# Graph network in fp32 on one core: edge sorting joined with the first layer, 16-bit one-hots with interleaved positions, and masks moved from VectorE to ScalarE

## Chip, cores and metric

One core of a Trainium2 chip runs the whole program in one launch. The metric is the device time of the kernel in microseconds, the median of several runs. The engines are named as in the profile: PE is TensorE, DVE is VectorE, ACT is ScalarE, POOL is GpSimd, and SP is the SyncE queue that issues most DMAs.

## What is computed

The reference runs four residual layers on 3125 nodes of 256 features:

```python
edge_index = jnp.stack([src, dst])
x = x + _L0_gnn_ref(_layernorm(x), edge_index, weight, attn_l, attn_r)
x = x + _L0_ffn_ref(_layernorm(x)[None], W_gat, att_src, att_dst, ..., W1, b1, W2, b2, L0_ffn_edge_index)[0]
x = x + _L1_gnn_ref(_layernorm(x), edge_weight, L1_gnn_weight, src, dst, edge_type_8)
x = x + _L1_ffn_ref(_layernorm(x)[None], Wg, bg, W1, b1, W2, b2)[0]
```

The first layer is an attention over the two ends of node i's edge (a gather of 3125 rows for each end). The second is a mixture of four experts whose scores come from a graph attention over 32768 edges: per destination node a softmax over its edges. The third is a relation network: 50000 edges, each adding a row of `h @ weight[type]` of its source node, times a weight, to its destination node, then relu. The fourth is a top-2 mixture of eight experts.

Both edge lists are sorted on the chip by destination. The list of 50000 (CC = 392 edges per partition) is brought into blocks of 128 destination nodes (NB = 25 blocks) for the third layer. The list of 32768 (CB = 256 edges per partition) is sorted fully by destination, and its source numbers are brought into that order, for the second layer's softmax.

## The kernel before

The program is written by engine, with semaphores by hand. Each engine works through its own list in order, so an instruction that waits holds all behind it.

**Head and first layer.** SP loads X, the attention weights, then the four lists of the 50000 edges (`edges_in_c`, L411 to 414; each as one DMA of 127 partitions and one of the rest), the ends of the first layer's edges, and small parameters. DVE forms the attention columns (L1401, L1402), the layer norm's statistics (L1344 to 1365), and for each of NT = 26 tiles of nodes a normed tile (L1371). PE transposes (L952, L953) and multiplies (L969), ACT copies and stores to `tab_val` (L659 to 684). When all tiles are done comes `bucket_places` on DVE with `bucket_counts` on PE: 25 block one-hots of 392 values (L1178), 28 products that count edges per block (L921), block starts (L1181 to 1189), then for each block two products (L934, L935), a scan (L1196) and a settlement (L1200); four PSUM bank pairs let PE be ahead. A product and a reduction over all blocks (L1217, L1219) and four small operations give each edge's place, and `places` is signalled after L1223. POOL gathers `tab_val` and `tab_left` for 25 tiles as soon as those tables are stored, and DVE mixes them (L1416 to 1429) together with the score tiles.

**Scatters.** POOL scatters the edge records one column of 128 records at a time (L574), 392 in all, in four batches c1 to c4 of 128, 112, 56 and 96, placed in its order between other work: gathers of the first layer, c1, the starts (25, L583), c2, the source gathers (256, L590), c3, the sums (25, L596), c4, and the relation gathers (416, L608). The starts wait for `segments_known`, the source gathers for `src_known`, the sums for `sums_out`. SP waits for all of c4 ahead of the stores of tile NT − 3 of the relation products, then loads `sorted_c` (L484), and goes on storing (L487). The relation gathers wait for all these stores.

**Sorting of the 32768 edges** (`edge_places`, on DVE from L1234, on PE from L860, on ACT from L731). First loop, 32 groups of 8 columns: DVE forms a one-hot of each edge's lane, 8 × 128 values (L1245), PE multiplies it with the one-hot of the block (L865) to count, ACT copies the counts (L734, a scattered write). Then a prefix scan over 6400 counts (L1257) and its parts (L1267, L1268). Second loop, 32 + 6 steps: the lane one-hot again (L1245), PE turns it (L888), ACT copies it (L742), PE compares every pair of the column's edges (L896), DVE multiplies with the mask `before` so that only earlier edges of the same lane count (`masked`, L1292), PE looks up the prefix and adds the earlier edges (L879, L880), DVE picks the block's value (L1299, L1302), and after each fourth group splits the position (L1309 to 1312). Six groups later DVE forms a one-hot of the position's lane (L1319) and of its unit (L1321, 8 × 256 values), ACT multiplies the first with the source number (L749, eight operations a group), and PE brings the numbers into order (L904). `src_known` is signalled after L1340. The first mixture's experts follow on PE.

All of the one-hots have one operand in SBUF and the other, the numbers 0 to 255 in fp32, in PSUM:

```python
tt(hot_lane[g % 2], lane_b[:, g * 8:g * 8 + 8].unsqueeze(2).to_broadcast([P, 8, P]),
   ps[7][:, 0:P].unsqueeze(1).to_broadcast([P, 8, P]), ALU.is_equal).then_inc(s("hot_lanes"), 1)
```

Of the kernel before, what the change touches and what calls it, by code (L numbers as in the profile page):

```python
# [32 lines left out]
def graph_layers(nc, x, src, dst, etype, eweight, w_gat, attn_l, attn_r, w_score, att_src, att_dst, b_gat, ln_gamma,  # L33
# [41 lines left out]
    with ExitStack() as ctx:  # L75
# [54 lines left out]
        split_f = sb("split_f", [P, 2, 32])  # L130
        pad_rec = sb("pad_rec", [P, 32, ROW])
        adm5 = sb("adm5", [P, NT, SH + 1])
# [86 lines left out]
        chosen_pre = part(SAME + 8 * P, 8, 2 * NB)  # L219
        LANES = SAME + 8 * P + 16 * NB  # L220
        lane_b = part(LANES, CB, dt=BF16)
# [3 lines left out]

        def ring(base, at, a, b, dt):
            flat = base.rearrange("p a b -> p (a b)")[:, at:at + a * b // 2]
            return flat.bitcast(dt).rearrange("p (a b) -> p a b", b=b)
        hot_lane = [ring(got[:], u * 4 * P, 8, P, BF16) for u in range(2)]
        hot_turn = [ring(got[:], (2 + u) * 4 * P, 8, P, BF16) for u in range(2)]  # L230
        place_lane = [ring(pay[:], u * 4 * P, 8, P, F16) for u in range(2)]
        place_val = [ring(pay[:], (2 + u) * 4 * P, 8, P, F16) for u in range(2)]
        place_unit = [ring(pay[:], (4 + 2 * u) * 4 * P, 8, 2 * P, F16) for u in range(2)]
# [119 lines left out]
        STAGES = [("val", BIG_TILES * 2, 32, NB), ("c1", 16, 16, 128), ("start", 16, 16, NB), ("c2", 16, 16, 112), ("src", 16, 16, CB),  # L353
                  ("c3", 16, 16, 56), ("sum", 16, 16, NB), ("c4", 16, 16, CC - 296), ("rel", 16, 16, TC)]
# [35 lines left out]
        def _(sp):  # L390
            sp.wait_ge(s("filled"), 1)
            sp.dma_start(X[:, 0:FULL, :], x[0:FULL * P, :].rearrange("(t p) d -> p t d", p=P)).then_inc(s("x_in"), 16)
# [17 lines left out]
            full, rest = EC // CC, EC % CC  # L410
            ohv, cnt, pk, di, si, ti, addr, wi = parts  # L411
            for o, i in ((di, dst), (si, src), (ti, etype), (wi, eweight)):
                sp.dma_start(o[0:full, :], i[0:full * CC].rearrange("(p c) -> p c", c=CC)).then_inc(s("edges_in_c"), 16)
                sp.dma_start(o[full:full + 1, 0:rest], i[full * CC:EC].rearrange("(o c) -> o c", o=1)).then_inc(s("edges_in_c"), 16)
# [226 lines left out]
        def _(act):  # L641
# [102 lines left out]
            def place_values(x):  # L744
# [3 lines left out]
                for q in range(8):  # L748
                    a = act.activation(place_val[x % 2][:, q, :], place_lane[x % 2][:, q, :], ACT.Copy, scale=src_mid[:, x * 8 + q:x * 8 + q + 1])  # L749
# [1120 lines left out]
```

## Time and profile before

| what | value |
|---|---|
| median of 3 runs | 2401.79 us (2400.41 to 2402.71) |
| the profiled execution, its own time | 2397.6 us |
| its span in the trace | 2395.7 us |
| PE busy | 1757.2 us, 73% |
| DVE busy | 1165.1 us, 49% |
| POOL busy | 1325.1 us, 55% |
| ACT busy | 498.0 us, 21% |

The profile shows one execution. Busy shares are averages over stages that have different limits, so they are read by stretch of time. The granted clock of PE stands as a share of full speed: 1.00 is 2.4 GHz, 0.50 is 1.2 GHz. Where an instruction is followed by the next of its engine before its own duration is over, the two overlap, and the distance of their starts is what one costs.

### The profile page before, as it was taken

Reading aid. Unit: us, or ns where it says so; the run is one execution under the profiler, and the core shown is the slowest. Engines: PE = TensorE matmul, PEld = TensorE weight load, DVE = VectorE, ACT = ScalarE, POOL = GpSimd, SP = SyncE. Lnnn points to the kernel's source line nnn. Section 1 sums busy time; section 2 is a strip of 40 time slices with the busy share of each in tenths; the row PEclk is TensorE's granted clock in tenths of the full one; section 3 lists DMA queues with packets and bytes.
Section 4 is the critical chain, followed back from the end, with each engine's and each line's share of the span. In section 5 each row is a group of like instructions: output and inputs, shape, how many; then the busy total and the mean of one; then the engine's idle time right before and its main releaser. Section 6 shows DMA issues by size and latency. Waiting matters only on the chain.

```text
span 2395.7 us, 27572 instructions
## 1 busy us (share of the span) xinstructions
PE 1757.2 (73%) x7112; PEld 1176.2 (49%) x7112; DVE 1165.1 (49%) x2333; ACT 498.0 (21%) x1128; POOL 1325.1 (55%) x1312
## 2 busy tenths in 40 slices
PE   2722315556999999007998899888986299999996
PEld 2302314443687877003443343333335188888886
DVE  3397799998411111825554666666655711111110
ACT  1202434555222221001220000000001032333222
POOL 0116787777777777567504777777770033333332
PEclk9755556665999999558997655655565599999998
DMA  3401000001122221055634333333335256676664
GB/s 99 106 11 35 7 1 3 3 3 49 30 59 52 59 53 48 21 161 165 219 145 134 105 105 105 105 105 105 105 102 131 81 162 189 189 201 191 200 188 132
DMA packets 200588, 237.45 MB, mean 99 GB/s; under 512 B 65189, under 2 KB 161130, under 8 KB 200202
## 3 DMA queue, kind: packets, MB, share of 16 engines
q1 hardware_dynamic: 123722, 141.22, 18.5%
q0 software_dynamic: 56592, 78.82, 14.8%
q10 hardware_dynamic: 20208, 16.62, 2.2%
q8 instruction: 29, 0.48, 0.1%
q14 instruction: 37, 0.30, 0.0%
HBM read 167.19 MB, written 68.25 MB: 98 GB/s over the span
## 4 chain that ended last, share of the span: by engine, by line
PE 46%; DVE 24%; POOL 13%; issue 8%; DMA 6%; ACT 1%; DVEq 0%; SPq 0%; ACTq 0%; POOLq 0%
POOL arena L608 12%; PE psum L1116 9%; PE psum L1128 9%; PE psum L1054 7%; PE psum L962 7%; PE psum L1042 6%; DMA arena<-tab_rel,arena 3%; DVE pay L1321 3%; DVE got L1245 3%; PE psum L1082 2%; DVE arena L1292 2%; DVE arena L1480 2%; PE psum L969 1%; DMA tab_val<-rows 1%; DVE pay L1319 1%
## 5 line engine op out<-in xcount | busy, mean ns | idle before, releaser
L608 POOL DMA_INDIRECT arena<-tab_rel,arena x416 | 393.2, 945 | 225.2 <-issue 108.1
L1082 PE MATMUL psum<-arena,hot 128*128 128x256 f32 x832 | 456.6, 658 | 74.8 <-DMA arena<-tab_rel,arena 51.6
L574 POOL DMA_INDIRECT rec_c<-arena x392 | 421.4, 1075 | 119.5 <-issue 119.5
L1082 PEld LDWEIGHTS psum<-arena,hot 128*128 128x128 f32 x832 | 196.4, 292 | 335.2 <-DVE hot L1526 151.5
L590 POOL DMA_INDIRECT pay<-tab_src,src_sorted x256 | 243.3, 951 | 78.0 <-issue 78.0
L1526 DVE TENSOR_SCALAR hot<-psum,arena 128x128 f32<-128x128 f32 x416 | 170.2, 410 | 183.8 <-PE psum L1082 175.0
L630 POOL DMA_INDIRECT acc_out<-arena,slot_ids x64 | 101.9, 1592 | 283.2 <-DVE arena L1840 184.2
L1116 PE MATMUL psum<-arena 128*128 128x256 f32 x1024 | 228.8, 382 | 0.8 <-ACT arena L836 0.8
L1128 PE MATMUL psum<-arena 128*128 128x256 f32 x1024 | 226.3, 379 | 0.0
L1837 DVE TENSOR_TENSOR arena<-psum,arena 128x256 f32<-128x256 f32 x64 | 27.2, 424 | 376.7 <-PE psum L1128 376.7
L1116 PEld LDWEIGHTS psum<-arena 128*128 128x128 f32 x1024 | 196.3, 192 | 28.2 <-ACT arena L836 1.2
L1128 PEld LDWEIGHTS psum<-arena 128*128 128x128 f32 x1024 | 192.2, 190 | 24.8
L1547 DVE TENSOR_TENSOR arena<-arena,psum 128x256 f32 x416 | 171.7, 413 | 32.5 <-issue 26.3
L844 ACT ACTIVATE arena<-psum,arena 128x256 f32<-128x256 f32 x256 | 121.1, 473 | 308.3 <-PE psum L1116 308.2
L962 PE MATMUL psum<-arena,xTs 128*128 128x512 f32 x416 | 184.0, 596 | 0.0
L1520 DVE TENSOR_TENSOR arena<-psum,b 128x256 f32<-128x256 f32 x100 | 42.4, 424 | 287.2 <-PE psum L1054 287.2
L1042 PE MATMUL psum<-arena 128*128 (+1 forms) x640 | 178.3, 438 | 0.6 <-DVEq L1505 0.6
L1054 PE MATMUL psum<-arena 128*128 128x256 f32 x800 | 176.1, 379 | 0.8 <-DVE arena L1520 0.7
L1054 PEld LDWEIGHTS psum<-arena 128*128 128x128 f32 x800 | 151.9, 190 | 24.1 <-issue 1.1
L1042 PEld LDWEIGHTS psum<-arena 128*128 128x128 f32 x640 | 123.2, 193 | 50.4 <-issue 2.6
L620 POOL DMA_INDIRECT arena<-tab_tok,slot_ids x64 | 63.7, 996 | 129.8 <-DVEq L1823 110.2
L776 ACT ACTIVATE arena<-psum,b 128x320 f32<-128x320 f32 x160 | 84.1, 527 | 243.8 <-PE psum L1042 243.8
(349 smaller groups left out, 1966.4 us busy)
## 6 DMA issues: line engine op xcount, KB each, us to landing
arena<-in_L_ffn_W SPq DMA_DIRECT2D x64, 1024.0 KB, 5.5
tab_rel<-arena SPq DMA_DIRECT2D x104, 256.0 KB, 2.1
tab_y<-arena ACTq DMA_DIRECT2D x20, 640.0 KB, 3.4
arena<-tab_y SPq DMA_DIRECT2D x20, 640.0 KB, 9.0
arena<-tab_rel,arena POOLq DMA_INDIRECT x416, 2.7
rec_c<-arena POOLq DMA_INDIRECT x392, 2.1
arena<-in_L_ffn_W SPq DMA_DIRECT2D x8, 512.0 KB, 5.4
pay<-tab_src,src_sorted POOLq DMA_INDIRECT x256, 2.4
```

What stands on the lines that cost most here:

```text
L574: pool.indirect_dma_start(rec_c, bass.IndirectOffsetOnAxis(ap=pk[:, c, 3:4].bitcast(I32), axis=0), pk[:, c, :], None).then_inc(slot, 16)
L590: pool.indirect_dma_start(pay[:, c, :], None, tab_src, bass.IndirectOffsetOnAxis(ap=src_sorted[:, c:c + 1], axis=0)).then_inc(slot, 16)
L608: pool.indirect_dma_start(rel_rows[:, j % 16, :], None, tab_rel, bass.IndirectOffsetOnAxis(ap=index_rel[:, j:j + 1], axis=0)).then_inc(slo ...
L844: act.activation(hid[u][:, f, :], ps[1 + f % 4][:, 0:MP], ACT.Gelu, bias=mb1[u][:, f:f + 1]).then_inc(s("gelu_done"), 1)
L962: mm = pe.matmul(ps[2 + q][:, :], xTs[:, u, kt, :], wrel[:, kt, q * 512:(q + 1) * 512], start=(kt == 0), stop=(kt == KT - 1))
L1042: mm = pe.matmul(ps[(f * 2 + half) % 4][:, 0:HALF], w1v[0][u][:, kt, f * P:(f + 1) * P], XT[:, kt, bass.ds(g * GT + half * HALF, HALF)], s ...
L1054: mm = pe.matmul(ps[4 + a % 4][:, 0:D], hT[p][:, f, a * P:(a + 1) * P], w2v[0][u][:, f, :], start=(f == 0), stop=(f == F0 - 1))
L1082: pe.matmul(ps[q % 4][:, 0:D], hot[:, q % 4, :], rel_rows[:, w * 8 + q, :], start=True, stop=True).then_inc(s("rel_spread"), 1)
L1116: mm = pe.matmul(ps[1 + f % 4][:, 0:MP], w1v[1][u][:, k, f * P:(f + 1) * P], tokT[u][:, k, :], start=(k == 0), stop=(k == KT - 1))
L1128: mm = pe.matmul(y, hid[u][:, f, b * P:(b + 1) * P], w2v[1][u][:, f, :], start=(f == 0), stop=(f == F1 - 1))
L1526: tsc(hot[:, r, :], ps[7][:, 0:P], rec_sb[:, bass.ds(j, 1), 1], rec_sb[:, bass.ds(j, 1), 2] if weighted else None, ALU.is_equal, *([ALU.mu ...
L1547: tt(av, av, ps[r][:, 0:W], ALU.add).then_inc(s(f"{key}_added"), 1)
```

## The change

- **Head.** The destination list is loaded first, by `load_edges`, with its own semaphore `dst_in_c`; every edge list is loaded as 112 partitions, 15 partitions and the rest. DVE forms the block one-hots and the block starts (`bucket_hots`, `bucket_starts`) ahead of the attention weights and the layer norm; PE's `bucket_counts` comes ahead of the first layer.
- **First layer.** The counts, scan and settlement of each block (`block_counts`, `block_scan`, `block_settle`) are put between the tiles of the first layer, two PSUM bank pairs instead of four. DVE's and PE's loops are written out. `bucket_places` is what is left, behind the tiles; the two operations that need the sources, types and weights are at its end.
- **Batches of scatters.** c1 to c4 have 80, 80, 48 and 184 scatters.
- **One-hots.** Four edges' values stand side by side in memory (position-major, groups of 4), in 16 bits; the numbers 0 to 255, each four times, are in SBUF in fp16 (`iota_quad`). PE and ACT read the one-hots at every fourth element.
- **Mask.** PE adds the mask matrix `before` to the comparison in PSUM, and ACT forms relu(sum − 1) in place of DVE's product. ACT's list per step is now: two copies, two masks, then the eight products of one-hot and source number, which stay on ACT.
- **Look-up.** The two halves of the prefix are added in PSUM by a further product, so DVE picks from 200 values instead of 400.

```diff
-        for key, n in (("c1", 128), ("c2", 112), ("c3", 56), ("c4", CC - 296)):
+        for key, n in (("c1", 80), ("c2", 80), ("c3", 48), ("c4", CC - 208)):
...
+            even = full // 16 * 16
+            def load_edges(o, i, landed_on):
+                sp.dma_start(o[0:even, :], i[0:even * CC].rearrange("(p c) -> p c", c=CC)).then_inc(s(landed_on), 16)
+                sp.dma_start(o[even:full, :], i[even * CC:full * CC].rearrange("(p c) -> p c", c=CC)).then_inc(s(landed_on), 16)
+                sp.dma_start(o[full:full + 1, 0:rest], i[full * CC:EC].rearrange("(o c) -> o c", o=1)).then_inc(s(landed_on), 16)
+            load_edges(di, dst, "dst_in_c")
...
+            def masked(g):
+                for half in range(2):
+                    act.wait_ge(s("same_mm"), g * 2 + half + 1)
+                    act.activation(same[g % 2][:, half * 4:half * 4 + 4, :], ps[2 + half].rearrange("p (q l) -> p q l", q=4), ACT.Relu,
+                                   bias=neg_one[:, 0:1]).then_inc(s("same_ready"), 1)
             for g in range(CB // 8 + 6):
                 if g < CB // 8:
                     turned(g)
+                    masked(g)
                 if g >= 6:
                     place_values(g - 6)
...
-                        pe.matmul(o[:, q * 2 * NB:(q + 1) * 2 * NB], hot_turn[g % 2][:, q, :], pre_parts[:, g * 8 + q, :], start=True, stop=False)
-                        mm = pe.matmul(o[:, (q * 2 + 1) * NB:(q + 1) * 2 * NB], same[g % 2][:, q, :], hot_blk[:, g * 8 + q, :], start=False, stop=True)
+                        pe.matmul(o, hot_turn[g % 2][:, q, :], pre_parts[:, c, 0:NB], start=True, stop=False)
+                        pe.matmul(o, hot_turn[g % 2][:, q, :], pre_parts[:, c, NB:2 * NB], start=False, stop=False)
+                        mm = pe.matmul(o, same[g % 2][:, q, :], hot_blk[:, c, :], start=False, stop=True)
...
                 def compare(g):
                     for half in range(2):
+                        pe.matmul(ps[2 + half].rearrange("p (q l) -> p q l", q=4), ident_b[:], before[:].unsqueeze(1).to_broadcast([P, 4, P]),
+                                  start=True, stop=False)
                         pe.wait_ge(s("turn_kept"), g * 2 + half + 1)
...
+            def block_counts(n):
+                o = parts[0][:, n, :]
+                if n == 1:
+                    pe.wait_ge(s("totals_read"), 1)
+                if n >= 2:
+                    pe.wait_ge(s("placed"), n - 1)
+                pe.matmul(ps[4 + n % 2 * 2][:, 0:CC], ones_b[:], o, start=True, stop=True)
+                pe.matmul(ps[5 + n % 2 * 2][:, 0:CC], upto[:], o, start=True, stop=True).then_inc(s("block_sums"), 1)
...
-            tiles("val", wg_sb)
+            for t in range(NT):
+                if t + 1 < NT:
+                    val_turn(t + 1)
+                if t + 1 < NB:
+                    block_counts(t + 1)
+                val_product(t)
...
+                def four_each(numbers, n):
+                    return numbers.rearrange("p (h r) -> p h r", r=4).unsqueeze(2).to_broadcast([P, 2, n, 4])
                 def lanes_of(g):
-                    tt(hot_lane[g % 2], lane_b[:, g * 8:g * 8 + 8].unsqueeze(2).to_broadcast([P, 8, P]),
-                       ps[7][:, 0:P].unsqueeze(1).to_broadcast([P, 8, P]), ALU.is_equal).then_inc(s("hot_lanes"), 1)
+                    tt(hot_lane[g % 2], four_each(lane_b[:, g * 8:g * 8 + 8], P),
+                       iota_quad[:, 0:P, :].unsqueeze(1).to_broadcast([P, 2, P, 4]), ALU.is_equal).then_inc(s("hot_lanes"), 1)
...
+                if k == "val":
+                    for t in range(NT):
+                        if t + 2 < NT:
+                            norm(t + 2, t % 2, False)
+                        if t < NB:
+                            block_scan(t)
+                        if t > 0:
+                            block_settle(t - 1)
...
+            bucket_hots()
+            bucket_starts()
             dve.wait_ge(s("x_in"), 32)
```

## Rows read from the trace of the kernel before

**Rows 1.** The chain that ended last, in order of time: start us, us, what.

```profile
150.44 10.38 DVE arena L1217
...
279.16 36.29 DVE got L1245 x32
...
575.98 2.45 ACT pay L749 x8
...
953.95 3.98 DMA tab_y<-arena
```

**Rows 2.** Busy time of each engine in three stretches.

```profile
core 0: us, PE busy (x) PEld busy (x) DVE busy (x) ACT busy (x) POOL busy (x), PEclk, DMA share, GB/s
0.00:35.00 35.00, 0.00 (x0) 0.00 (x0) 16.89 (x54) 1.60 (x2) 3.79 (x20) 1.00 0.36 118
35.00:90.00 55.00, 38.82 (x137) 27.61 (x138) 10.99 (x28) 17.62 (x67) 0.00 (x0) 0.84 0.54 123
352.00:580.00 228.00, 128.99 (x1280) 95.03 (x1280) 222.14 (x258) 112.56 (x320) 172.98 (x181) 0.64 0.05 10
```

**Rows 3.** The timeline of SP's queue: start us, us, queue and line, what.

```profile
3.87 0.46 SPq L392 DMA_DIRECT2D X<-in_x  x1
...
1260.33 0.32 SPq L484 DMA_DIRECT2D arena<-rec_c  x1
```

**Rows 4.** The timeline of DVE in the head; in brackets the idle time before.

```profile
18.75 0.42 DVE L1401 TENSOR_TENSOR arena<-wg_sb,ar_b 128x256 f32<-128x256 f32 x1 [12.73 <-DMA wg_sb<-in_L_gnn_weight]
...
35.06 0.74 DVE L1371 TENSOR_SCALAR xn<-X,mean,rstd 128x256 f32<-128x256 f32 x2
...
93.63 5.97 DVE L1178 TENSOR_SCALAR arena<-arena,iota_blk 128x392 bf16 x25 [0.34 <-DVE arena L1174]
113.38 0.52 DVE L1181 TENSOR_REDUCE bnum<-psum 128x25 f32<-128x350 f32 x1 [13.78 <-PE psum L921]
...
115.38 1.84 DVE L1196 TENSOR_TENSOR_SCAN arena<-psum,bz 128x392 f32<-128x392 f32 x2
...
179.83 0.86 DVE L1223 SCALAR_TENSOR_TENSOR arena<-arena 128x392 int32<-128x392 int32 x1
```

**Rows 5.** Groups of instructions over the span: busy us, mean ns, idle before.

```profile
L590 POOL DMA_INDIRECT pay<-tab_src,src_sorted x256 | 243.3, 951 | 78.0 <-issue 78.0
...
L742 ACT CAST got<-psum 128x512 bf16<-128x512 f32 x64 | 34.4, 589 | 93.4 <-PE psum L888 93.4
L734 ACT CAST arena<-psum 128x200 bf16<-128x200 f32 x32 | 33.5, 1048 | 16.9 <-PE psum L865 14.4
...
L934 PE MATMUL psum<-arena,ones_b 128*128 (+1 forms) x25 | 12.4, 495 | 13.9 <-DVE arena L1200 13.9
...
L1426 DVE TENSOR_TENSOR arena<-got,share 128x1280 f32<-128x1280 f32 x5 | 7.5, 1491 | 0.2
```

**Rows 6.** The timeline of DVE in the second loop of the edge sorting.

```profile
384.94 1.21 DVE L1245 TENSOR_TENSOR got<-arena,psum 128x1024 bf16<-128x1024 bf16 x1
386.07 1.28 DVE L1292 TENSOR_TENSOR arena<-psum,before 128x512 bf16<-128x512 f32 x2
...
389.48 2.28 DVE L1321 TENSOR_TENSOR pay<-split_f,psum 128x2048 f16<-128x2048 f32 x1
391.68 1.21 DVE L1245 TENSOR_TENSOR got<-arena,psum 128x1024 bf16<-128x1024 bf16 x1
...
580.40 0.42 DVE L1340 TENSOR_SCALAR src_sorted<-psum 128x256 int32<-128x256 f32 x1 [2.26 <-PE psum L904]
```

**Rows 7.** The timeline of POOL: scatters, first sum gather, last of c4, first relation gather.

```profile
229.37 1.00 POOL L574 DMA_INDIRECT rec_c<-arena  x1 [0.30 <-issue]
...
317.96 13.43 POOL L574 DMA_INDIRECT rec_c<-arena  x1 [0.30 <-issue]
...
1025.49 0.98 POOL L596 DMA_INDIRECT arena<-tab_sum,seg_end  x1 [30.57 <-DMA tab_sum<-arena]
...
1183.44 0.96 POOL L574 DMA_INDIRECT rec_c<-arena  x1 [0.30 <-issue]
...
1283.23 0.99 POOL L608 DMA_INDIRECT arena<-tab_rel,arena  x1 [98.83 <-DMA tab_rel<-arena]
```

More of the change, by code:

```diff
@@ L409, in _ @@
                 sp.dma_start(o, i, allow_slow_non_contiguous=True).then_inc(s("attn_in"), 16)
[L410 to L414, printed above, removed]
+            for o, i in ((si, src), (ti, etype), (wi, eweight)):
+                load_edges(o, i, "edges_in_c")
             for c, v in ((0, dst), (1, src)):
@@ L887, in turn @@
                         for q in range(4):
-                            mm = pe.matmul(ps[half][:, q * P:(q + 1) * P], hot_lane[g % 2][:, half * 4 + q, :], ident_b[:], start=True, stop=True)
+                            mm = pe.matmul(ps[half][:, q * P:(q + 1) * P], hot_lane[g % 2][:, half, :, q], ident_b[:], start=True, stop=True)
                         mm.then_inc(s("turn_mm"), 1)
@@ L895, in compare @@
                             h = hot_turn[g % 2][:, half * 4 + q, :]
-                            mm = pe.matmul(ps[2 + half][:, q * P:(q + 1) * P], h, h, start=True, stop=True)
+                            mm = pe.matmul(ps[2 + half][:, q * P:(q + 1) * P], h, h, start=False, stop=(q == 3))
                         mm.then_inc(s("same_mm"), 1)
@@ L987, in tiles, with val_turn, val_product @@
                 both(NT // 2 - 1, False, True)
-            pe.wait_ge(s("attn_weights"), 1)
-            tiles("val", wg_sb)
+            bucket_counts()
+            def val_turn(t):
+                pe.wait_ge(s("xn_val"), t + 1)
+                if t >= 2:
+                    pe.wait_ge(s("xT_val"), t - 1)
+                for k2 in range(KT):
+                    mm = pe.transpose(ps[t % 2][:, k2 * P:(k2 + 1) * P], xn[:, t % 2, k2 * P:(k2 + 1) * P], ident[:])
+                mm.then_inc(s("tp_val"), 1)
+            def val_product(t):
+                pe.wait_ge(s("xT_val"), t + 1)
+                if t >= 2:
+                    pe.wait_ge(s("val_copied"), t - 1)
+                    pe.wait_ge(s("left_copied"), t - 1)
+                for kt in range(KT):
+                    mm = pe.matmul(ps[2 + t % 2][:, 0:D + 2 * HEADS], xTs[:, t % 2, kt, :], wg_sb[:, kt, :], start=(kt == 0), stop=(kt == KT - 1))
+                mm.then_inc(s("prod_val"), 1)
+            block_counts(0)
+            val_turn(0)
+            pe.wait_ge(s("attn_weights"), 1)
+            for t in range(NT):
[4 more added lines that the diff above has]
+                val_product(t)
             pe.wait_ge(s("val_copied"), NT)
-            bucket_counts()
             pe.wait_ge(s("placed"), NB)
@@ L1157, in _ @@
             dve.sem_inc(s("filled"), 1)
+            ch(dve.memset(neg_one[:], -1.0))
             ch(dve.memset(pad_rec[:], 0.0))
@@ L1285, in edge_places @@
                 dve.sem_inc(s("segments_known"), 1)
-                def masked(g):
-                    for half in range(2):
-                        dve.wait_ge(s("same_mm"), g * 2 + half + 1)
-                        if g >= 2 and half == 0:
-                            dve.wait_ge(s("pos_mm"), g - 1)
-                        tt(same[g % 2][:, half * 4:half * 4 + 4, :], ps[2 + half].rearrange("p (q l) -> p q l", q=4),
-                           before[:].unsqueeze(1).to_broadcast([P, 4, P]), ALU.mult).then_inc(s("same_ready"), 1)
                 def placed(g):
@@ L1329, in edge_places @@
                         lanes_of(g)
-                    if 0 < g <= groups:
-                        masked(g - 1)
                     if 1 < g < groups + 2:
@@ L1390, in layer_norm @@
                 norm(1, 1, True)
-                both(0, True, False)
-                with dve.Fori(1, NT // 2 - 1) as i:
-                    both(i, False, False)
-                both(NT // 2 - 1, False, True)
+                if k == "val":
[6 more added lines that the diff above has]
+                            block_settle(t - 1)
+                else:
+                    both(0, True, False)
+                    with dve.Fori(1, NT // 2 - 1) as i:
+                        both(i, False, False)
+                    both(NT // 2 - 1, False, True)
+            bucket_hots()
+            bucket_starts()
             dve.wait_ge(s("x_in"), 32)
```

117 lines of the change are left out of this document (49 added, 68 removed).

## The prediction

> **What bounds the kernel now.** I read the chain that ended last first, in order of time. It is VectorE (DVE) work for most of the time up to 580 us, then TensorE (PE) work of the first mixture of experts up to 954 us, then scans, the relation products, the gathers and the second mixture [rows 1]. The change touches the part before 580 us and the lengths of the POOL scatter batches, so everything after 580 us should shift as a block, except where a batch comes late. The stretches of time [rows 2] show the same: in 352 to 580 us DVE is busy 222.1 of 228.0 us, POOL 173.0, PE 129.0 at a mean clock of 0.64, ACT 112.6. PE's clock stands at 1.00 in the first 35 us, though PE does nothing there, and at 0.84 in the first layer's tiles. The DVE timeline of the head [rows 4] shows what stands one behind the other: the attention weights from 18.75 us, the first tile's norm at 35.06, block one-hots at 93.63 (5.97 us), a wait of 13.78 us for PE's 28 count products, then 25 scans and settlements up to 150.44 [rows 1], a product and a reduction, and the places at 179.83 + 0.86 = 180.7 us.
>
> **Part 1, head and first layer.** The destination list is loaded first and in even pieces. SP issues its first DMA at 3.87 us, in 0.46 [rows 3]; after three of them I let the list be there at 7.5 (an estimate; a us more would cost a us). Four preparing operations of about 0.5 us and the 25 one-hots (5.97 us [rows 4]) end at 16. The 28 count products took 13.78 us at the low clock, 0.49 each; the clock is 1.00 at that time of the run [rows 2], so bounds are 4 and 14 us, and I take 10, since a loop's own overhead doesn't go with the clock. The block starts take 2.0 (113.38 to 115.38 [rows 4]). That is 28. Then the unchanged 16.3 us from the weights to the first norm (18.75 to 35.06 [rows 4]): first norm at 44.5 instead of 35.1. It costs 9.5 us.
>
> The 26 tiles took 55 us [rows 2], 2.1 each. The scans took (150.44 − 115.4)/25 = 1.40 us a block. Joined, a block's two count products wait for the settlement two blocks before, and the scan waits for them: 1.40 plus PE's answer. At the low clock one such product is 0.5 us [rows 5], so the answer is 0.6 to 1.0. DVE's norm (0.4) lies inside that wait. PE has per tile 38.8/26 = 1.5 us [rows 2] plus the pair, so 1.9 at the high clock, 3.2 at the low. Period: between 2.05 and 3.2, I take 2.3, as the clock was mostly high there: 60 us. What is queued behind PE's wait is the tile's own product and ACT's copies; it is inside the 2.3. Even loads and an earlier start leave fewer loads beside the tile stores, which I count only as absence of further loss. Last settlement at 104.5.
>
> The product, the reduction and the four small operations take 30.2 (150.44 to 180.7), and the two that moved behind them 1.4: places at 136.2 instead of 180.7. **Gain 44.5** (20 to 57). POOL's first ten gathers start some 15 us after the last tile, at about 120, and end five of them before 136, so the mixing starts then and its unchanged 88 us follow.
>
> **Part 2, set-up and first counting loop.** A new copy of 1024 values from PSUM costs 1.2. The 32 one-hots took 36.3 us [rows 1], 1.13 each. If DVE halves them, ACT's copy of 1048 ns [rows 5] bounds: 33.6. **Gain 1.4 net.**
>
> **Part 3, main loop.** A DVE period is 391.68 − 384.94 = 6.74 us [rows 6]. Removed: the two masks, 1.28 [rows 6]. The product and reduction behind the look-up work on 200 values instead of 400: −0.4. The one-hots (1.21 and the same again for 128 lanes, 2.28 for 256 units) go from an element a cycle to two if 16-bit operands help. The only 16-bit one-source operation here does 392 values in 0.239 us [rows 4], 0.61 ns a value; at that 1024 take 0.62 and 2048 take 1.25. So DVE comes to about 3.5 us; unaided, 5.3.
>
> ACT then sets the period. Per group: two copies of 589 ns that overlap to 1.07 us, the two masks, now the same shape, another 1.07, and eight products of one-hot and source number, 2.45 [rows 1, 5]: 4.6. ACT is in order, so the mask stands between the copies and the eight products and waits for PE's comparison of the copies just made: 0.4 to 1.1 exposed. I take 5.1. PE's work was 129.0 us for 32 groups [rows 2], 4.0 each at clock 0.64. Added are eight more 25-column products (0.3) and twice 512 columns (0.4 to 0.9): 4.7 at the old mix of clocks, near 4.3 if the clock is high and 5.7 if low.
>
> The loop: six groups without placing at 3.3, 26 at 5.1, six of placing alone at 2.5 (ACT's 2.45), end 2.8: 170 us against 228.0 (352 to 580 [rows 2]; it ends at 580.40 [rows 6]). **Gain 58** (28 to 70). So src_sorted comes 104 us earlier, at 476.5.
>
> **Part 4, POOL.** POOL's scatters start at 229.37 [rows 7], 44.5 earlier after the change: 185. A POOL operation is 0.95 + 0.30 = 1.26 us [rows 5]. 80 of them end at 286, plus what the prefix scan costs: one scatter took 13.43 us beside it [rows 7], the five after it were stretched too: 310. Then 25 starts and 80 scatters, 133 us. The new one-hots read two SBUF operands, where the old ones read one from PSUM. That is what the prefix scan does, and a POOL operation waited it out. With three such DVE operations a period POOL loses some 1.0 us in 5.1: 160 us, end at 470, before src_known at 476. Cover of the 256 gathers (321 us, end 798): the mixture of experts, which ended at 954 [rows 1] and now at 850. Even at half POOL's pace they would end by 840. So POOL's slowdown costs nothing here.
>
> The batch c4 is another matter. It grows from 96 to 184 scatters, 88 × 1.26 = 111 us, and it can't start before the sums are out (1025.49 [rows 7]). It ended at 1183.44 + 0.96. Shifted by 104 and 111 longer it ends, landed, at about 1194. SP asks for it ahead of tile 23's stores, at 1260.33 [rows 3], now 1156. SP is in order: all stores of tiles 23 to 25, and DVE's copy of the index, queue behind the wait. So SP stands for 38 us. Of the 22.9 us between that point and the first relation gather (1283.23 [rows 7]) some 11 to 12 are PE work that goes on during the wait; left are the sorted load, two tiles' stores and the last copies. **Loss 27** (15 to 38). Before, c4 was done 76 us ahead of need.
>
> **Sum.** 44.5 + 1.4 + 58 − 27 = 77. The profiled execution took 2397.6 us (span 2395.7), giving 2320.6; the median of the runs is 4.2 above it: **2325 us**.
>
> **Rivals.**
> 1. PE's clock stays low and PE sets both joined stages. For it: mean clock 0.64 in the loop [rows 2]. Against: PE at its limit is busy throughout, and it was at a high clock in busy stages. Tiles at 3.2 (+23), loop at about 6.2 a group (+29): one of them gives about 2352, both 2377. Chance 0.17.
> 2. The one-hots gain nothing: the 16-bit change doesn't do what it says. DVE sets 5.5 a group, and the counting loop stays: +12, 2338. Chance 0.07.
> 3. DVE waits for POOL in each two-operand one-hot, up to 0.95 us each, three a group: DVE 3.5 + 2.9 = 6.4 in 26 groups, +34, 2359. Against: the five mixing products on two SBUF operands beside POOL's gathers kept a mean of 1491 ns for 1280 values [rows 5], no stretch. Chance 0.05.
> The Trainium skill ("SBUF — State Buffer", Who interferes with whom) has this rule: an instruction with two SBUF inputs contends with a GpSimd instruction that reads SBUF, and issue order decides who blocks. By it DVE too could block; POOL's 13.43 us agrees with one half, the 1491 ns don't show the other.
> 4. Slower: ACT reads the one-hots at every fourth element. The bound is ACT's scattered write: 200 values in 1048 ns, where 512 contiguous ones take 589 [rows 5] and 200 would take some 330; extra 3.6 ns a value. On 128 values that is +0.46 us each, +3.65 a group: 8.75 us, loop 287 instead of 170: 2442. It decides from the point where the eight take 2.4 us more (77/32), 0.30 us each. Against: that row writes 512 bytes apart, this reads 8 bytes apart. Chance 0.06.
> The Trainium skill ("SBUF — State Buffer", Door 1: The DMA port swizzle) says that 16-byte lines need two hits each, which 8-byte steps give; by that there is no penalty and the sum stands. No row here shows an 8-byte step.
>
> **Numbers.** Forecast 0.60, rival 1 0.17, 2 0.07, 3 0.05, 4 0.06, and 0.05 for a larger gain (no late c4, tiles at 2.05). Range 2296 to 2377. 0.2% (5 us) is about what a measurement can tell. Faster 0.92, same 0.01, slower 0.07: only rival 4, or several losses at once, reach the time of before.
>
> **What would show it.** Right: first norm near 44 us, places near 136, loop period near 5.1 us with ACT rarely idle and its masks waiting on PE, src_sorted near 476, POOL scatters of more than 0.96 us in the loop, SP's sorted load near 1194 with POOL's first relation gather some 35 us behind where the shift alone would put it. Wrong: DVE one-hots still at 1.2 us; ACT's eight products over 2.45 us; PE busy all of the loop at half clock; the src gathers ending after the experts; or c4 done before SP asks.

## The result, and the profile after

The changed kernel takes **2300.91 us** (median of four runs, 2299.56 to 2301.28), the kernel before 2401.1 us (2398.27 to 2402.71). The ratio is 0.9583, with a 95% interval of 0.9566 to 0.9600. The profiled span is 2299.5 us, against 2395.7 before: 96.2 us less. Line numbers from here on are those of the changed kernel; in rows of an experiment they can differ from it by a few.

The timeline of DVE in the head and the first layer: start us, us, line, what, and in brackets the idle time before it and who ended it.

```profile
6.72 0.52 DVE L1208 TENSOR_SCALAR arena<-arena 128x392 int32<-128x392 int32 x1 [0.71 <-DMA arena<-in_dst]
8.94 5.87 DVE L1213 TENSOR_SCALAR arena<-arena,iota_blk 128x392 bf16<-128x392 bf16 x25
28.60 0.53 DVE L1218 TENSOR_REDUCE bnum<-psum 128x25 f32<-128x350 f32 x1 [13.79 <-PE psum L942]
46.93 0.73 DVE L1393 TENSOR_SCALAR xn<-X,mean,rstd 128x256 f32<-128x256 f32 x2
...
54.13 0.97 DVE L1233 TENSOR_TENSOR_SCAN arena<-psum,bz 128x392 f32<-128x392 f32 x1 [0.27 <-PE psum L956]
55.03 0.60 DVE L1237 SCALAR_TENSOR_TENSOR arena<-arena,badj,psum 128x392 f32<-128x392 f32 x1
55.54 0.41 DVE L1393 TENSOR_SCALAR xn<-X,mean,rstd 128x256 f32<-128x256 f32 x1
56.22 0.97 DVE L1233 TENSOR_TENSOR_SCAN arena<-psum,bz 128x392 f32<-128x392 f32 x1 [0.28 <-PE psum L956]
...
100.03 10.37 DVE L1242 TENSOR_TENSOR arena<-arena 128x9800 f32<-128x9800 f32 x1
...
131.25 0.53 DVE L1251 COPY arena<-arena 128x392 f32<-128x392 f32 x1
132.12 0.18 DVE L1449 TENSOR_TENSOR share<-left,got 128x20 f32<-128x20 f32 x1 [0.34 <-DVE arena L1251]
```

The first norm is 11.9 us later than before (46.93 against 35.06 [rows 4]), and a tile with its block takes 56.22 − 54.13 = 2.09 us. The product that stood at 150.44 [rows 1] stands at 100.03, the places are done at 131.8 instead of 180.7.

The same timeline in the first counting loop and in the main loop:

```profile
235.73 0.69 DVE L1277 TENSOR_TENSOR got<-arena,iota_quad 128x1024 bf16<-128x1024 f16 x1 [0.21 <-PE psum L883]
236.63 0.74 DVE L1277 TENSOR_TENSOR got<-arena,iota_quad 128x1024 bf16<-128x1024 f16 x1 [0.21 <-PE psum L883]
...
387.92 0.70 DVE L1343 TENSOR_TENSOR pay<-split_f,iota_quad 128x1024 f16<-128x1024 f16 x1 [0.23 <-PE psum L925]
388.53 1.22 DVE L1345 TENSOR_TENSOR pay<-split_f,iota_quad 128x2048 f16<-128x2048 f16 x1
389.66 0.69 DVE L1277 TENSOR_TENSOR got<-arena,iota_quad 128x1024 bf16<-128x1024 f16 x1
390.26 0.36 DVE L1323 TENSOR_TENSOR arena<-psum,arena 128x200 f32<-128x200 f32 x1
...
392.55 0.70 DVE L1343 TENSOR_TENSOR pay<-split_f,iota_quad 128x1024 f16<-128x1024 f16 x1 [1.53 <-PE psum L925]
...
453.96 0.42 DVE L1362 TENSOR_SCALAR src_sorted<-psum 128x256 int32<-128x256 f32 x1 [3.46 <-PE psum L925]
```

A period is 392.55 − 387.92 = 4.63 us against 6.74 [rows 6] (over 25 periods 4.63 against 7.02: every fourth group also splits positions, which the full DVE of before had to fit in), and DVE now idles in it. The lane one-hots take 0.69 us and the unit ones 1.22, where they took 1.2 and 2.28 [rows 6]. The loop begins at 297.74 and ends at 453.96: 156.2 us instead of 228. What sets it shows in the busy times of a stretch in its middle (us, then busy us and count of PE, PEld, DVE, ACT and POOL, PE's granted clock, DMA share, GB/s):

```profile
330.00:430.00 100.00, 86.17 (x1083) 55.85 (x1082) 72.06 (x132) 99.85 (x261) 80.19 (x66) 1.00 0.03 3
```

and in the groups of the same stretch (busy us, mean ns, idle before):

```profile
L586 POOL DMA_INDIRECT rec_c<-arena x54 | 66.8, 1237 | 16.5 <-issue 16.5
L761 ACT ACTIVATE pay<-pay,src_mid 128x128 f16<-128x128 f16 x174 | 54.6, 407 | 0.0
L766 ACT ACTIVATE arena<-psum,neg_one 128x512 bf16<-128x512 f32 x44 | 27.9, 684 | 0.2
L754 ACT CAST got<-psum 128x512 bf16<-128x512 f32 x43 | 22.9, 587 | 0.0
L1343 DVE TENSOR_TENSOR pay<-split_f,iota_quad 128x1024 f16<-128x1024 f16 x22 | 15.3, 695 | 25.9 <-PE psum L925 25.9
```

ACT is busy 99.85 of 100 us and idles 0.2 us in all ahead of its masks; PE runs at the granted clock 1.00, its high level, and is busy 86.17. DVE waits 25.9 us, by its label for PE's placing product, but that product needs ACT's eight products of one-hot and source number; run 5 tells the two apart. POOL's scatters take 1237 ns, against 957 before.

Behind the loop, the timelines of POOL and of SP's queue:

```profile
1169.55 0.96 POOL L586 DMA_INDIRECT rec_c<-arena  x1 [0.30 <-issue]
1186.85 0.99 POOL L620 DMA_INDIRECT arena<-tab_rel,arena  x1 [16.35 <-DMA tab_rel<-arena]
```

```profile
1103.29 31.25 SPq L499 DMA_DIRECT2D tab_rel<-arena  x20
1172.08 0.32 SPq L496 DMA_DIRECT2D arena<-rec_c  x1
1172.46 10.93 SPq L499 DMA_DIRECT2D tab_rel<-arena  x12
```

SP has issued its stores by 1134.5 and stands until 1172.08, 37.5 us: it waits for the last batch c4, whose last scatter starts at 1169.55. A product of DVE's among the scans behind the source gathers (L1614, at 851.1 instead of 977.7 us) moved by 126.7 us, the first relation gather by 96.4 (1283.23 [rows 7]): 30.3 us were given back.

**The account.** Head and first layer 48.9 (the mixing begins at 132.12 instead of 181.04), from there to the main loop, with the set-up and the counting loop, 5.7, main loop 71.8, given back 30.3: 96.1, and the span shows 96.2.

### The profile page after: what moved, and what is told of

The parts are those of the page before. It is cut to its first block, busy times and chain, and to the rows that moved or that the text cites. A ratio compares the mean times of both kernels' runs of the same rounds, so it can differ in the third digit from the quotient of the medians.

```text
span 2299.5 us, 27922 instructions
## 1 busy us (share of the span) xinstructions
PE 1731.2 (75%) x7432; PEld 1161.0 (50%) x7432; DVE 1037.9 (45%) x2271; ACT 530.7 (23%) x1192; POOL 1353.7 (59%) x1312
## 4 chain that ended last, share of the span: by engine, by line
POOL 45%; PE 25%; issue 15%; DMA 7%; DVE 7%; ACT 1%; DVEq 0%; SPq 0%; ACTq 0%; POOLq 0%
POOL rec_c L586 18%; POOL arena L620 12%; POOL pay L602 11%; PE psum L1155 10%; PE psum L1167 9%; DMA arena<-tab_rel,arena 5%; PE psum L1121 2%; DVE arena L1513 1%; POOL tab_start L595 1%; POOL arena L608 1%; POOL left L578 1%; POOL got L576 1%; PE psum L984 1%; PE psum L1145 1%; PE psum L942 1%
## 5 line engine op out<-in xcount | busy, mean ns | idle before, releaser
L1121 PE MATMUL psum<-arena,hot 128*128 128x256 f32 x832 | 448.0, 649 | 112.7 <-DMA arena<-tab_rel,arena 91.6
L586 POOL DMA_INDIRECT rec_c<-arena x392 | 442.8, 1129 | 119.5 <-issue 119.5
L1559 DVE TENSOR_SCALAR hot<-psum,arena 128x128 f32<-128x128 f32 x416 | 170.2, 410 | 180.7 <-PE psum L1121 170.4
```

The source lines that it names most:

```text
L586: pool.indirect_dma_start(rec_c, bass.IndirectOffsetOnAxis(ap=pk[:, c, 3:4].bitcast(I32), axis=0), pk[:, c, :], None).then_inc(slot, 16)
L1121: pe.matmul(ps[q % 4][:, 0:D], hot[:, q % 4, :], rel_rows[:, w * 8 + q, :], start=True, stop=True).then_inc(s("rel_spread"), 1)
L1559: tsc(hot[:, r, :], ps[7][:, 0:P], rec_sb[:, bass.ds(j, 1), 1], rec_sb[:, bass.ds(j, 1), 2] if weighted else None, ALU.is_equal, *([ALU.mu ...
```

## Experiments

Eleven kernels, each the changed kernel with one edit, but the last. Times are medians; the changed kernel is 2300.9. The code is shortened where it isn't a single line of the kernel.

**1. Thirty scatters moved out of the last batch.**

```diff
-("c3", 48), ("c4", CC - 208)
+("c3", 78), ("c4", CC - 238)
```

> Edit: 30 scatters are moved from the last batch (184 to 154) to the batch ahead of the sums' gathers (48 to 78), where POOL idles 38.2 us in the changed kernel. Theory (the late last batch makes SP stand 38 us and costs 30): SP finds c4 landed when it asks near 1134 us of the span, POOL's first relation gather comes at about 1157 instead of 1186.9, time 2271 us (2268 to 2275). Rival (the stand is covered by TensorE work of the relation products, and the 30 us come from something else, as contention of the scatters with the tile stores): SP's stand goes, the time stays within 5 us of 2301. Second rival (the 30 scatters move the sums' gathers late): 2285 or more.

Measured: **2274.5 us**, ratio to before 0.9469 (0.9453 to 0.9485). The timelines of POOL and SP's queue:

```profile
1132.37 0.96 POOL L586 DMA_INDIRECT rec_c<-arena  x1 [0.30 <-issue]
1159.22 0.99 POOL L620 DMA_INDIRECT arena<-tab_rel,arena  x1 [25.89 <-DMA tab_rel<-arena]
```

```profile
1104.40 31.26 SPq L499 DMA_DIRECT2D tab_rel<-arena  x20
1136.23 0.32 SPq L496 DMA_DIRECT2D arena<-rec_c  x1
```

SP asks at 1135.7 and gets the batch at once. The gather comes 27.6 us earlier. Of the 2.7 missing to 30.3, 1.3 is that the 78 scatters end just after the sums are out (sum gathers from 900.1 instead of 898.8). The theory holds; both rivals fall.

**2. The batches of the kernel before, in the changed kernel.**

```diff
-("c1", 80), ("c2", 80), ("c3", 48), ("c4", CC - 208)
+("c1", 128), ("c2", 112), ("c3", 56), ("c4", CC - 296)
```

> Edit: batch lengths as in the kernel before (128, 112, 56, 96) in the changed kernel. Theory (80 more scatters stand ahead of the source gathers, 1.25 us each, so these begin 100 us later, near 567, and end near 890, 40 us after the experts end at 851; SP no longer stands): 2301 - 30 + 40 = 2311, range 2303 to 2325, with VectorE's scans waiting for the last source gathers. Rival (the gathers have more slack than their end shows, since scans need them one by one): 2271, the gain of a c4 that is never late.

Measured: **2347.5 us**, ratio 0.9774 (0.9758 to 0.9790). The direction was right, the size not. The first scan's operand in DVE's timeline, and the group of the sum gathers (ns min/median/max, first and last start):

```profile
890.58 2.29 DVE L1586 TENSOR_TENSOR arena<-arena,pay 128x1024 f32<-128x1024 f32 x1 [62.89 <-DMA pay<-tab_src,src_sorted]
```

```profile
L608 POOL DMA_INDIRECT arena<-tab_sum,seg_end x25: 941/945/991, 973.4 to 1003.5; - x25
```

The scans' first step waits 62.9 us for the last gather and starts at 890.6; in the changed kernel it starts at 831.3, not at the 851 that I had taken, which belongs to a later step. That is 59.3. Then the 56 scatters ahead of the sum gathers end at 973.4, 15 us after the sums are out. The sum gathers start 73.3 us behind those of run 1 (900.1), and the first relation gather 73.1 behind its 1159.2, at 1232.3. So the shorter first batches are no detail: with before's, the late source gathers cost 73 us against run 1, where neither they nor the last batch are late, and the changed kernel would be 46.6 us slower than it is, although its last batch would then be in time.

**3. The row of numbers from PSUM, in 32 bits.** Output and source numbers stay 16-bit and interleaved. PSUM holds each number once, so the row is also broadcast along its innermost dimension: its step there is zero.

```diff
-tt(place_unit[x % 2], four_each(...), iota_quad[:].unsqueeze(1).to_broadcast([P, 2, CB, 4]), ...)
+tt(place_unit[x % 2], four_each(...), ps[7][:, 0:CB].unsqueeze(1).unsqueeze(3).to_broadcast([P, 2, CB, 4]), ...)
```

> Edit: the one-hots keep their interleaved 16-bit output and 16-bit source numbers, but the row of numbers is read from PSUM in 32 bits, as before. Theory (the rate needs all operands in 16 bits in SBUF): lane one-hots 0.69 to 1.21 us, unit ones 1.22 to 2.28, VectorE 3.33 + 2.10 = 5.4 us a group, above ScalarE's 4.63: main loop +22, counting loop 32 x 0.25 = +8, time 2330 (2322 to 2338); POOL's scatters in the loop fall from about 1.24 to 0.96 us, which brings nothing. Rival (the interleaved layout alone brings the rate): one-hots stay at 0.7, time 2301.

Measured: **2331.5 us**, ratio 0.9708 (0.9692 to 0.9724). Groups of the stretch 330 to 430 us:

```profile
L586 POOL DMA_INDIRECT rec_c<-arena x72 | 69.0, 958 | 21.9 <-issue 21.9
L1345 DVE TENSOR_TENSOR pay<-split_f,psum 128x2048 f16<-128x2048 f16 x19 | 43.3, 2281 | 0.0
L1277 DVE TENSOR_TENSOR got<-arena,psum 128x1024 bf16<-128x1024 f16 x19 | 23.1, 1216 | 0.2
```

(The view prints this PSUM operand's shape with the other's type.) The double rate is gone, and POOL's scatters are back at 958 ns. Three things changed at once (SBUF, the 16 bits and the innermost step of one), so this run doesn't show by itself which of them the rate needs; the theory above, that it needs 16 bits in SBUF, is not shown by it.

**4. All operands 16-bit and in SBUF, but not interleaved.** The number row has step one, the edge's own value step zero along it.

```diff
-four_each(lane_b[:, g * 8:g * 8 + 8], P), iota_quad[:, 0:P, :].unsqueeze(1).to_broadcast([P, 2, P, 4])
+lane_b[:, g * 8:g * 8 + 8].unsqueeze(2).to_broadcast([P, 8, P]), row16[:, 0:P].unsqueeze(1).to_broadcast([P, 8, P])
```

> Edit: all operands of the one-hots stay 16-bit and in SBUF, but the layout is edge by edge as before (the number row has step one, the edge's own value step zero along the row), and TensorE and ScalarE read the one-hots contiguously. Theory (a step of zero in the innermost dimension loses the double rate): lane one-hots near 1.2 us, unit ones near 2.3, time 2325 to 2335, as with numbers from PSUM, but with POOL's scatters still slowed. Rival (16 bits alone do it, the interleaving does nothing): one-hots 0.69, time 2301; ScalarE's eight products would show what the strided read costs, 407 ns now against 386 before.

Measured: **2332.3 us**, ratio 0.9711 (0.9695 to 0.9727). The same groups:

```profile
L586 POOL DMA_INDIRECT rec_c<-arena x33 | 49.9, 1511 | 10.1 <-issue 10.1
L761 ACT ACTIVATE pay<-pay,src_mid 128x128 f16<-128x128 f16 x151 | 46.0, 391 | 0.0
L1345 DVE TENSOR_TENSOR pay<-split_f,iota_quad 128x2048 f16<-128x2048 f16 x19 | 43.4, 2285 | 0.0
L1277 DVE TENSOR_TENSOR got<-arena,iota_quad 128x1024 bf16<-128x1024 f16 x19 | 23.2, 1221 | 0.2
```

16 bits alone bring nothing; interleaving is what brings the rate. That is a rule of the Trainium skill ("VectorE: DVE Perf Modes", Mode 2×_1P), which asks for 16-bit operands with a step of one, so that a read fetches two. This run, which breaks only the step of one, agrees with it (2285 and 1221 ns); run 3 breaks both halves, and that the 16 bits are needed too no run here shows alone. ACT's products read contiguously here: 391 ns, against 407 at every fourth element in the changed kernel and 397 in run 3, whose period is nearly this one's (5.40 and 5.42 us), so the step costs 2 to 4%. And with POOL's scatters at 1511 ns instead of 958, the source gathers start at 511.7 against 485.6 us, and the two times differ by 0.9 us: POOL's slowdown is hidden.

**5. The product of one-hot and source number on DVE.**

```diff
-for q in range(8):
-    a = act.activation(place_val[x % 2][:, q, :], place_lane[x % 2][:, q // 4, :, q % 4], ACT.Copy, scale=src_mid[...])
+tt(place_val[x % 2], place_lane[x % 2], four_each(src_mid[:, x * 8:x * 8 + 8], P), ALU.mult)   # src_mid in fp16, place_val interleaved
```

> Edit: the products of one-hot and source number leave ScalarE (eight instructions, 2.51 us a group) and become one interleaved 16-bit product on VectorE. Theory (ScalarE's 4.63 us set the main loop, VectorE has 3.33 and TensorE 3.99 at the high clock): the product costs 0.69 us as the one-hots do, VectorE comes to 4.0, the period to 4.0 to 4.4, the loop ends 8 to 16 us earlier, time 2290 (2285 to 2293). Rival (a third resource, the chain from turn to mask to look-up, sets 4.6): 2301. Second rival (one more operation on two SBUF operands delays POOL's gathers past the 44 us of slack they have): slower than 2301.

Measured: **2278.7 us**, ratio 0.9488 (0.9472 to 0.9503). The stretch 330 to 430 us, columns as above, and the new group:

```profile
330.00:430.00 100.00, 94.88 (x1138) 62.95 (x1134) 97.39 (x174) 50.40 (x86) 79.89 (x67) 0.97 0.03 3
```

```profile
L1339 DVE TENSOR_TENSOR pay<-pay,src_mid 128x1024 f16<-128x1024 f16 x28 | 19.1, 683 | 0.0
```

ACT falls to 50.4, DVE and PE are both nearly full. 25 periods take 411.56 − 313.89 = 97.7 us, 3.91 each instead of 4.63 (18 us), and src_sorted comes at 432.6 instead of 454.0. The theory holds, with more than its 8 to 16 us: the waits of up to 0.4 us that I had added to DVE's 4.0 are not there, and the end of the loop is 3 us shorter too, as ACT's eight products stood last in it. One more instruction also adds less than its duration, since it starts some 0.09 us before the printed end of the one ahead (in the changed kernel, 387.92 + 0.70 = 388.62, and the next starts at 388.53).

**6. The masks back on DVE.**

```diff
-    act.activation(same[...], ps[2 + half]..., ACT.Relu, bias=neg_one[:, 0:1])
+    tt(same[...], ps[2 + half]..., before[:].unsqueeze(1).to_broadcast([P, 4, P]), ALU.mult)   # DVE; PE adds no mask product
```

> Edit: the masks go back to VectorE (two products with the constant mask, 1.28 us a group), TensorE does not add the mask product. Theory (ScalarE is the bound at 4.63 with the masks, 3.36 without; VectorE goes from 3.33 to 4.61 and becomes it, and its wait for TensorE's comparison is exposed): period 4.7 to 5.1, time 2301 to 2314. Rival (ScalarE's relief is worth more, since VectorE overlaps its operations): period 4.2, time 2290.

Measured: **2298.5 us**, ratio 0.9571 (0.9555 to 0.9587). In the stretch 330 to 430 us:

```profile
330.00:430.00 100.00, 81.87 (x1053) 54.11 (x1052) 97.73 (x178) 76.25 (x218) 78.97 (x70) 0.91 0.03 3
```

The bound swaps from ACT to DVE, as the theory has it, but the period is 4.55 us, not 4.7 to 5.1, and the time is 2.4 us *below* the changed kernel's. Given the cheap one-hots, moving the masks to ACT brings nothing as long as ACT also makes the products.

**7. The 28 count products written out.**

```diff
-with pe.Fori(1, CC // w - 1) as c:
+for c in range(1, CC // w - 1):
```

> Edit: the 28 count products of the head are written out instead of a loop. Theory (their 470 ns each at full clock are the loop's own time, 350 columns take less): the 13.8 us between the last block one-hot and the first reduction fall to 4 to 8, the first layer starts as much earlier, time 2292 to 2295. Rival (470 ns is what a product with this strided one-hot operand takes, loop or not): 2301.

Measured: **2296.8 us**, ratio 0.9568 (0.9552 to 0.9583).

```profile
21.75 0.52 DVE L1218 TENSOR_REDUCE bnum<-psum 128x25 f32<-128x350 f32 x1 [7.12 <-PE psum L942]
```

13.79 us became 7.12. PE's timeline divides the gain. First two rows of this run, then the first product behind the 28 in the changed kernel, and for comparison before's, and the busy times and the clock of the stretch of before's 28:

```profile
14.77 5.12 PE L942 MATMUL psum<-arena,ones_b 128*128 128x350 bf16 x17 [14.77 <-DVE arena L1213]
19.68 2.03 PE L942 MATMUL psum<-arena,ones_b 128*128 128x350 bf16 x11
```

```profile
28.36 0.53 PE L955 MATMUL psum<-arena,ones_b 128*128 128x392 bf16 x1
```

```profile
113.14 0.53 PE L934 MATMUL psum<-arena,ones_b 128*128 128x392 bf16 x1
```

```profile
99.75:113.10 13.35, 12.55 (x28) 2.95 (x29) 0.00 (x0) 0.00 (x0) 5.20 (x6) 0.50 0.12 21
```

Written out, the first 17 products start 0.29 us apart, the last 11 some 0.17. In the loop they start 0.49 apart, in the changed kernel as in the kernel before, where the granted clock is 0.50. So the changed kernel's ran at the low level too, although the views print 1.00 for that stretch: the trace has no record of the clock before 52.04 us (in this run none before 19.81, where the products speed up). The product of 392 columns says the same: 0.53 us at 28.36, as in before's low stretch, and 0.34 from 53.59 on. So the expectation's "full clock" is wrong. The loop itself costs 0.49 − 0.29 = 0.20 us a product, 5.4 us in all; the other 1.2 us are the last products, which run at the high level after 17 back to back. The first norm comes 6.9 us earlier, the mixing 5.8, the span is 5.8 shorter; of the median 4.2 remain.

**8. Scans and settlements behind the first layer again.**

```diff
-for t in range(NT): norm(t + 2); block_scan(t); block_settle(t - 1)
+for t in range(NT): norm(t + 2)
+for n in range(NB): block_settle(n); block_scan(n + 2)      # four blocks in flight; PE's counts move likewise
```

> Edit: the block scans and settlements run behind the first layer's 26 tiles again, four blocks in flight; the head's one-hots and totals stay ahead of it. Theory (joined, the 25 blocks cost nothing: the tile period of 2.09 us is TensorE's and ScalarE's, as before the change): the tiles keep 2.05 us, and 25 blocks of 1.40 us come behind: +35, time 2336 (2330 to 2340). Rival (the join stretches the tiles, which alone would now run at 1.6 us): +22, time 2323.

Measured: **2329.4 us**, ratio 0.9700 (0.9684 to 0.9716). DVE's timeline:

```profile
87.14 0.41 DVE L1392 TENSOR_SCALAR xn<-X,mean,rstd 128x256 f32<-128x256 f32 x1 [1.34 <-PE psum L1009]
...
94.56 1.84 DVE L1232 TENSOR_TENSOR_SCAN arena<-psum,bz 128x392 f32<-128x392 f32 x2 [7.00 <-PE psum L954]
...
129.62 10.37 DVE L1241 TENSOR_TENSOR arena<-arena 128x9800 f32<-128x9800 f32 x1
```

It lies between the theory's 2336 and the rival's 2323, and the rival's mechanism is there: alone, a tile takes some 1.7 us (the third norm starts at 47.98, the last, 23 tiles on, at 87.14). The join adds 0.4 us to each of 26 tiles, 10 us, and saves the 35 us behind them (94.56 to 129.62) and the handover of some 5 ahead of the first scan: 29.6 us at the product, 28.5 in the median.

**9. Edge lists in uneven pieces.**

```diff
-sp.dma_start(o[0:even, :], ...)      # 112 rows
-sp.dma_start(o[even:full, :], ...)   # 15 rows
+sp.dma_start(o[0:full, :], ...)      # 127 rows
```

> Edit: each edge list is loaded in one piece of 127 rows and its rest, as before, instead of 112 rows, 15 rows and the rest; the order of the loads stays. In the kernel before, the DMA share was 0.47 to 0.92 at 50 to 80 us and ScalarE waited 8.9 us for tile stores; in the changed kernel 0.16 to 0.21 and 0.6 us. Theory (uneven pieces keep few DMA engines long, which is what slowed the tiles of before): the destination list lands 2 to 5 us later and the tiles go at 2.2 to 2.4 us with ScalarE waiting for stores again: time 2305 to 2312. Rival (what freed the DMA share is that the first layer now starts 12 us later, behind the loads): 2301 to 2303.

Measured: **2314.2 us**, ratio 0.9638 (0.9622 to 0.9654). DVE's first wait, and the busy times of two stretches:

```profile
14.92 0.52 DVE L1207 TENSOR_SCALAR arena<-arena 128x392 int32<-128x392 int32 x1 [8.90 <-DMA arena<-in_dst]
```

```profile
50.00:65.00 15.00, 8.49 (x34) 6.17 (x35) 11.48 (x28) 3.97 (x10) 0.00 (x0) 1.00 0.50 129
65.00:80.00 15.00, 10.38 (x49) 6.25 (x48) 11.69 (x20) 4.64 (x18) 0.00 (x0) 1.00 0.94 171
```

The list lands 8.2 us later (14.92 against 6.72), and the loads run on beside the tiles (DMA share 0.50 and 0.94; in the changed kernel 0.16 and 0.21), which costs 2.9 more by the product at 111.08 instead of 100.03. So even loads are worth 11 us of span, 13 of the median; they made the join's early list possible. The Trainium skill ("DMA: Bandwidth & Descriptors", Why a DMA increments its semaphore by 16 and not by 1) says that a DMA is spread over the largest number of engines, up to 16, that divides its slowest dimension: 127 goes to one, 112 to 16. The 8.2 us agree with it; no row here shows single engines.

**10. The sorted list loaded last.** Batches as changed; SP's wait for c4 and its load go behind all relation stores, DVE's copy of the index behind the last tile.

```diff
-if t == NT - 3:
-    all_landed("c4"); ...; sp.dma_start(sorted_c, ...)
...
+all_landed("c4"); ...; sp.dma_start(sorted_c, ...)      # behind the loop over tiles
```

> Edit: batch lengths as changed (last batch 184), but SP waits for the last batch and loads the sorted list behind the stores of all relation tiles, and VectorE takes its copy of the index behind the last tile. Theory (most of the 30 us come from tile stores queued behind SP's wait, the rest from the late batch itself): the tile stores end near 1156, the batch still lands at 1172, the load takes 6 us, and the first relation gather comes at 1180 instead of 1186.9: time 2293 (2291 to 2297). Rival (the queue behind SP is the whole cost, the batch lands earlier than SP's wait shows): gather at 1160, time 2274. Second rival (TensorE's last tiles were not held up at all): 2301.

Measured: **2293.3 us**, ratio 0.9548 (0.9532 to 0.9564). The load is issued at 1171.9 and the first relation gather starts at 1178.0, 8.9 us earlier. So the 30.3 us divide: the late batch itself forces about 21 of them, the stores queued behind SP's wait 9. (The median moved by 7.6.)

**11. Together**: 5, 7 and 10, with batches of 80, 80, 58 and 174.

> Edit: the product on VectorE, the count products written out, the sorted list loaded last, and batches of 80, 80, 58 and 174. The runs alone gave 22 us for the product, 4 to 6 for the written-out counts and 27 for the batch. Theory (they act on different stretches and add up, if POOL keeps up: sums out at 872, POOL free of its 58 scatters by then, last batch landed near 1124 beside relation stores at 1130): time 2248 (2244 to 2254). Rival (POOL, now without idle time between 175 us and its last scatter, is the bound, and every scatter delays something): 2258 to 2265.

Measured: **2253.0 us**, ratio **0.9383** (0.9367 to 0.9398), 48 us below the changed kernel. POOL's gathers in the views of their lines:

```profile
L607 POOL DMA_INDIRECT arena<-tab_sum,seg_end x25: 940/944/985, 871.6 to 901.6; - x25
L619 POOL DMA_INDIRECT arena<-tab_rel,arena x416: 942/946/987, 1137.6 to 1656.4; - x139
```

The sums are gathered at 871.6, as wanted. The last scatter starts at 1128.9 and the sorted list is loaded at 1131.6, 4.4 us after the last relation store is issued: the batch is the bound again, by a few us.

## Why the prediction came out right, step by step

The forecast was 2325 us with a range of 2296 to 2377; the time is 2300.9, in the range but 24 us off its centre. The mechanisms were those forecast. The sizes were not, nearly all on one side.

**Head and first layer: 48.9 us, forecast 44.5.** The list was there at 6.7 (estimated 7.5). The count products took 13.79 us again, not 10. The step "the clock is 1.00 at that time of the run [rows 2]" failed: that row is of a stretch in which PE did nothing, and the products ran at the low level here as before, 0.49 us apart (run 7). Of those 0.49, 0.20 are the loop's own time. The other way went the tiles: 2.09 us, not 2.3. Two errors met there. I read before's 2.1 us a tile as PE's and ACT's own pace, and it was not: without the join they go at 1.7 (run 8). And I counted the even loads "only as absence of further loss"; they are worth 11 us (run 9), of which the early list, 8.2, was in the forecast and the 2.9 beside the tiles were not. In the kernel before, the edge lists were still loading beside the tiles, and the granted clock was 0.84 there, against 1.00 in run 8's; how much of the 0.4 us each of the two cost, no run separates.

**Set-up and first counting loop: 5.7, forecast 1.4.** ACT's copy of 1048 ns was to bound it. The period is 0.90 us (235.73 to 236.63), though a copy's printed mean here is 1216 ns: ACT's copies overlap, as DVE's instructions do. That was to be seen before, where two copies of 589 ns took 1.07, and I had used it for those alone.

**Main loop: 72 us, forecast 58.** That ACT would set it was right, and rivals 1 and 2 fell: the clock was 1.00 in the middle of the loop, and the one-hots took 0.69 and 1.22 us, the 0.62 and 1.25 of the forecast. The term that failed is "0.4 to 1.1 exposed", ACT's wait for PE's comparison: it is nil (0.2 us in 100), and the period is 4.63, the forecast's own 4.6 of pure ACT work, not 5.1. By the order of the program PE can compare the first half while ACT still copies the second. 25 periods of 0.47 us are 11.8 of the 14 missing. DVE's own sum was wrong without harm. From the row named it is 6.74 − 1.28 − 0.4 = 5.06 us unaided and, less 2.21 for the three one-hots, 2.85; the prediction says 5.3 and 3.5. The row's period has no splitting of positions. Measured are 5.40 us a period unaided (run 3) and some 3.3 us busy here (72.06 us in 21.6 periods). As that is below ACT's 4.63, nothing hung on it. The look-up's shorter rows, 0.36 us each where before's product and reduction took 0.56 and 0.57, have no run of their own; while DVE idles they bring nothing.

**POOL: hidden, as forecast, but with less cover.** Scatters took 1.24 us, the source gathers began at 467.1, 12.7 us *after* src_sorted, and ended at 788 (798 forecast). The cover ended at 831 and not at 850, because all of it had moved up. 43 us of slack were left, and run 2 shows what lies behind them. The prediction spoke of the longer c4 only as a loss; that it bought this slack was not in it.

**The late batch: 30.3, forecast 27.** Run 1 takes it away, run 10 divides it.

**Rival 3** (DVE blocked by POOL) fell: one-hots with two SBUF operands kept 0.69 us (681 to 747 ns in all 64 of L1277) with POOL busy 80 of 100 us. Only POOL waits: behind the prefix scan one scatter took 13.05 us. **Rival 4** (ACT's strided read) fell too: 397 to 407 ns against 391, where it needed 0.30 us more each.

The sum was 77 us and came to 96: 4 more from the head, 4 from the counting loop, 14 from the main loop, less 3 at the batch. The head's 4 are in part luck: a loss of 2.4 us up to the first norm and a gain of 6.9 from there to the last settlement, neither foreseen, met there.

## What to carry to other kernels

When work moves from one engine to another, sum both engines' periods again with everything else that the change makes cheaper: here the cheap one-hots left DVE idle 28 of 100 us beside a full ACT, and one 0.69 us instruction on DVE in place of eight on ACT was worth 22 us. When an early stage gets faster, an unchanged in-order queue (POOL's 1.25 us a scatter) has to be divided anew between what waits for it: of one and the same 392 scatters, three divisions gave 2274.5, 2300.9 and 2347.5 us. And a 16-bit one-hot gets the double rate only if the broadcast lies outside the innermost dimension (run 4), so interleave the edges, here by four.

## What the runs showed of the hardware that I had not expected

- A PE loop over single products of 350 columns costs 0.49 us for each, the same products written out 0.29, both at PE's low level, and 0.17 at the high one (run 7). What the loop costs at the high level no row here shows. A granted clock of 1.00 ahead of the trace's first clock record is no reading: in the head of the changed kernel PE ran at the low level under it.
- A DVE instruction that doesn't need the result of the one ahead starts some 0.09 us before that one's printed end, also with two SBUF operands (388.53 behind 387.92 + 0.70); one that needs it doesn't (387.32 behind 386.93 + 0.36 in the changed kernel). Summed durations overstate a period by that much for each of the first kind; ACT's scattered copies, 1216 ns by their mean, even followed each other at 0.90 us.
- POOL's issue of a scatter waits out a DVE instruction on two SBUF operands, and its mean follows their length: 958 ns with numbers from PSUM, 1237 with one-hots of 0.69 and 1.22 us, 1511 with ones of 1.2 and 2.3. The other direction was never seen.
- An ACT read of 16-bit values 8 bytes apart costs 2 to 4% (397 in run 3 and 407 in the changed kernel, against 391 ns in run 4, for 128 values).
